# Low halves of the shares ahead of gate sum, squares and router weights on VectorE; POOL fetches first, then makes the norm

## The diff under test

On VectorE the four calls of `keep_low_shares` move ahead of the reciprocal of the gate sum, the sum of squares and the router weights; a drain that stood between lies behind them now. On POOL the norm, made from those squares, moves from its place ahead of the copy of `hn` to the end of the step, behind the fetch of a later tile's rows. No instruction is added or removed.

```diff
@@ POOL, step of the later layers
                 if k is not None or 0 <= off < T:
-                    after(pool, squares_s, n + 1)
-
-                    after(pool, lg_s, T + n)
-                    pool.tensor_tensor(norm[:, :], squares[:, :], powr[:, 0:1], ALU.pow).then_inc(norm_s, 1)
                     after(pool, h_norm, T + n + 1)
                     pool.sem_inc(taken, 1)
                     pool.tensor_copy(tile(hres, k, off), hn[:, :]).then_inc(h_kept, 1)
                 if k is not None or 0 <= off + 6 < T:
                     fetch(k, off + 6)
+                if k is not None or 0 <= off < T:
+                    after(pool, squares_s, n + 1)
+
+                    after(pool, lg_s, T + n)
+                    pool.tensor_tensor(norm[:, :], squares[:, :], powr[:, 0:1], ALU.pow).then_inc(norm_s, 1)
@@ VectorE, step of the later layers
                     dve.tensor_scalar(xn[:, :], tile(xres, k, off + 3), mv[:, 1, 0:1], root[:, 1:2],
                                       ALU.subtract, ALU.mult).then_inc(x_norm, 1)
+                if has(1 - E_LAG):
+                    for c in range(4):
+                        keep_low_shares(m + 1, (off + 1 - E_LAG) % 2, c)
                 dve.drain()
                 if has(-1):
                     dve.reciprocal(grec[:, :], gsum[:, :])
@@
                 dve.drain()
                 if has(-1):
                     dve.tensor_scalar(tile(rw, k, off - 1), gpr[:, :], grec[:, 0:1], None, ALU.mult)
-                if has(1 - E_LAG):
-                    for c in range(2):
-                        keep_low_shares(m + 1, (off + 1 - E_LAG) % 2, c)
-                if has(1 - E_LAG):
-                    for c in range(2, 4):
-                        keep_low_shares(m + 1, (off + 1 - E_LAG) % 2, c)
```

## The computation

```python
def _gating(hidden_states, sim_matrix, gates):
    logits = _l2norm(flat, -1) @ _l2norm(sim_matrix, 0) - jax.nn.sigmoid(gates)
    gated = jax.nn.relu(logits)
    ...
    masked = jnp.where(mask > 0, gated, -jnp.inf)
    return jax.nn.softmax(masked, axis=-1)
rw = _gating(hidden_states, sim_matrix, gates).reshape(b, t, E)
q = jnp.einsum('btc,ech,bte->bth', hidden_states, q_proj, rw)
k = jnp.einsum('btc,ech,bte->bth', hidden_states, k_proj, rw)
v = jnp.einsum('btc,ech,bte->bth', hidden_states, v_proj, rw)
...
attn = jax.nn.softmax(scores, axis=-1)
ao = jnp.einsum('bqk,bkh->bqh', attn, v)
out = jnp.einsum('bth,ehc,bte->btc', ao, o_proj, rw)
```

## Where the time went without the edit

| what | us |
|---|---|
| median of 3 runs (lowest, highest) | 2029.06 (2028.66, 2033.54) |
| the profiled execution, and its span | 2026.96, 2024.9 |
| PE busy in the span | 1695.2 (84%) |
| DVE busy | 1411.5 (70%) |
| ACT busy | 1165.3 (58%) |
| POOL busy | 1006.8 (50%) |
| PE busy in each 200 us from 1000 to 1800 | 192.66 to 192.82, granted clock 1.00 |
| POOL idle before the root (L682), of it until DVE veps (L1169) | 232.2, 232.1 |

### Profiler output for the unedited kernel

How to read it: one execution, slowest core, us unless ns; L and a number is a source line. 1 busy time by engine, 2 the same in 40 slices (tenths; PEclk the granted TensorE clock), 3 DMA queues, 4 the chain that set the end, 5 groups by cost and what they waited for, 6 DMA issues and landing times.

```text
span 2024.9 us, 53194 instructions
## 1 busy us (share of the span) xinstructions
PE 1695.2 (84%) x15277; PEld 1306.1 (65%) x15277; DVE 1411.5 (70%) x4591; ACT 1165.3 (58%) x3374; POOL 1006.8 (50%) x1504
## 2 busy tenths in 40 slices
PE   3976999980028986689999999999999999999996
PEld 2875888870017885567666667666676676666663
DVE  2786888867881112777887777877787777877762
ACT  2766888860003332356666666666666666666664
POOL 3222333330004444426766667666676667666454
PEclk9997999995559998599999999999999999999998
DMA  5000000000005463101111011101111011100000
GB/s 183 14 20 12 25 22 25 22 23 11 23 5 82 79 80 54 33 15 22 23 23 20 19 23 23 23 17 22 23 23 23 16 23 23 23 19 20 12 5 7
DMA packets 91187, 58.81 MB, mean 29 GB/s; under 512 B 16768, under 2 KB 82688, under 8 KB 91136
## 3 DMA queue, kind: packets, MB, share of 16 engines
q1 hardware_dynamic: 84480, 44.57, 7.6%
q0 software_dynamic: 6656, 13.64, 6.4%
HBM read 44.28 MB, written 13.89 MB: 29 GB/s over the span
## 4 chain that ended last, share of the span: by engine, by line
PE 55%; DVE 19%; issue 8%; DVEq 7%; ACT 4%; DMA 3%; POOL 2%; SPq 1%; POOLq 0%; ACTq 0%
PE psP L1607 14%; PE psO L1449 11%; PE psR L1441 7%; PE psS L1433 4%; DVE xsT L1094 3%; PE psS L1569 3%; DVEq L1215 2%; PE psS L1681 2%; ACT pT L1238 2%; PE psS L1629 2%; DVE arena L936 2%; PE psR L1579 2%; PE psO L1579 2%; DMA rows_in<-h_rows,token 2%; ACT arena L1341 1%
## 5 line engine op out<-in xcount | busy, mean ns | idle before, releaser
L1607 PE MATMUL psP<-w,xsT 128*128 128x384 f16 x3072 | 541.1, 326 | 2.3 <-ACT qkv L1355 2.3
L1607 PEld LDWEIGHTS psP<-w,xsT 128*128 128x128 f16 x3072 | 299.7, 98 | 185.5 <-issue 2.6
L712 POOL TENSOR_TENSOR arena<-arena 128x512 f32<-128x512 f32 x192 | 341.7, 1780 | 36.1 <-POOL arena L712 20.8
L1341 ACT ACTIVATE arena<-psS,rwz 128x128 f32<-128x128 f32 x1024 | 278.8, 401 | 85.2 <-PE psS L1681 79.5
L1238 ACT COPY pT<-psR 128x512 f32<-128x512 f32 x256 | 151.8, 593 | 160.7 <-PE psR L1441 160.4
L1449 PE MATMUL psO<-vx,pT 128*64 128x18 f32 x4096 | 241.4, 215 | 1.5 <-ACT pT L1238 1.5
L1449 PEld LDWEIGHTS psO<-vx,pT 128*64 128x64 f32 x4096 | 228.7, 141 | 5.4 <-issue 1.5
L659 POOL DMA_INDIRECT rows_in<-h_rows,token x80 | 75.7, 946 | 238.7 <-DVE token L1053 144.2
L776 DVE TENSOR_REDUCE mx<-psS 128x16 f32<-128x1024 f32 x128 | 156.7, 1224 | 52.6 <-PE psS L1433 45.4
L1441 PE MATMUL psR<-ident,es 128*128 128x128 f32 x1024 | 170.5, 291 | 14.7 <-ACT pT L1238 13.4
L1681 PE MATMUL psS<-wo,aoT 128*128 128x512 f16 x768 | 179.1, 384 | 0.9 <-DVE aoT L1219 0.9
(11 more groups left out here) (300 smaller groups left out, 3264.2 us busy)
## 6 DMA issues: line engine op xcount, KB each, us to landing
ctok<-in_ctx_dram SPq DMA_DIRECT2D x128, 64.0 KB, 1.8
vdup<-in_ctx_dram SPq DMA_DIRECT2D x128, 64.0 KB, 2.8
expert_rows<-rows_out SPq DMA_DIRECT2D x40, 128.0 KB, 2.0
h_rows<-hres SPq DMA_DIRECT2D x32, 128.0 KB, 1.8
arena<-in_L_ffn_W_dram SPq DMA_DIRECT2D x16, 256.0 KB, 4.2
out_dram<-result SPq DMA_DIRECT2D x64, 64.0 KB, 2.6
fetched<-expert_rows,fetch_row POOLq DMA_INDIRECT x128, 3.5
rows_in<-h_rows,token POOLq DMA_INDIRECT x80, 4.1
```

The costliest lines, as they stand in the source:

```text
L712: pool.tensor_tensor(z[:, 0:4, :], z[:, 0:4, :], z[:, 4 * c:4 * c + 4, :], ALU.add).then_inc(z_half, 1)
L1341: w = act.activation(z[:, e, :], psS[:, c, (e % 4) * DM:(e % 4 + 1) * DM], ACT.Copy, scale=rwz[:, off % 2, e:e + 1])
L1607: w = pe.matmul(psP[:, 0:3 * DM], xsT[:, buffer, x_part, e, :], w16[:, w_part, e, :], start=(e == 0 and part == 0), stop=(e == E1 - 1 and ...
```

## Expected

TensorE was taken to bound the later layers' loop; of a 0.62 us gap about 0.42 us stays won after 0.15 to 0.2 us of new wait, over some 60 steps 25 us: 2029 - 25 = 2004 us, range 1992 to 2023.

## Timing with the edit

Faster: a run takes 1.1% less time than it did.

The changed kernel took 2006.12 us (median of 4 runs, 2004.51 to 2009.47), against 2028.86 us for the kernel before in the same comparison (2028.4 to 2033.54): a ratio of 0.9885, 95% interval 0.9864 to 0.9905, so 1.15% faster. The profiled execution took 2009.47 us with a span of 2007.6 us.

A forecast was written before the change was run, and what follows sets the result against it.

The forecast's parts named there:

- The gap: TensorE's wait in front of the band products for VectorE's low halves, 0.62 us a step, can close whole.
- The part given back: The moved block delays VectorE's low half of aoT; TensorE's transposes of the probabilities wait 0.15 to 0.2 us a step.
- the one on POOL: POOL's norm, squares in, is used almost a step later; POOL idles 232.1 us, so its order costs and brings nothing.
- The way to the slower side: Low halves bound to ScalarE end no earlier; aoT's low half ends 0.93 us later: 2036 us; slower 0.05.

## Looking back

### Why the prediction was right, and where a step of it was wrong

**The gap closed.** The main cause of the measured gain: TensorE bounds these layers, and its one regular idle time, 0.62 to 0.69 us a step in front of the band products, was spent waiting for VectorE's low halves of the shares, which stood behind the gate sum, squares and router weights. With the low halves in front of that block this idle time is gone: before, the waits view had 36.2 us for it in 55 waits, and after it has 0.7 us in 2. The low halves were predicted to end 0.36 us before the product ahead of the band products does; they ended 0.44 us before it (1516.28, 1516.72).

Two details of this step were off, and they cancelled. The prediction had ScalarE's high halves hold VectorE back, so that the low halves would start 0.27 us behind the end of xn (1506.60 to 1506.87). They started 0.03 us behind it in one kind of step (1513.77, 1513.80) and 0.16 in the other (1495.94, 1496.10), against 0.93 us before, so most of the block's time was won. And the prediction let TensorE start at the end of the low halves. In the kernel before, where TensorE waited for them, it started 0.24 and 0.33 us behind that end in alternate steps (1510.00 to 1510.33 is one of the second kind); in the changed kernel it starts 0.28 and 0.33 us behind it (1516.28 to 1516.56, 1498.58 to 1498.91), with no idle time. The gap did close, but with almost nothing to spare: of the predicted 0.36 us in hand such a handoff would have left 0.03 us.

**The part given back was undersized.** The prediction had the moved block delay VectorE's low half of aoT, for which TensorE's transposes of the probabilities wait, and priced that new wait at 0.15 to 0.2 us a step. It measured 0.22 and 0.42 us in alternate steps, 0.32 on average, 17.5 us in 54 waits. The delay itself was put nearly right: from the end of the low halves to the start of aoT's low half 1.35 us (1509.35 to about 1510.7), measured 1.47 us in one kind of step (1516.28 to 1517.75) and 1.33 in the other (1498.58 to 1499.91). What makes the merge start later in every second step is open. The term that was left out is the handoff again: TensorE starts 0.14 us behind the end of aoT's low half (1518.10 to 1518.24, 1500.26 to 1500.40). The rest is that TensorE was ready for the transposes 0.03 to 0.09 us earlier than was put.

That this wait gives back part of the gain is borne out: with the router weights moved behind aoT's low half it was gone, and the kernel took 2000.0 us, 1.56% under the kernel before instead of 1.15%. The two intervals still touch (ratios of 0.9819 to 0.9869 and 0.9864 to 0.9905), but the step in the traces fell as well, from 17.77 to 17.59 us. That is 0.18 us of the 0.32; part of the rest is in the next waits: POOL's sum held ScalarE's weighting of the expert outputs up by 0.17 us, and TensorE stood 0.18 us ahead of the band products in every second step.

**The sum came out, in part by luck:** the omitted handoffs were not foreseen to leave the first gap closed, and the new wait is about twice what was put. Predicted were 0.42 us a step over some 60 steps, 25 us, 2004 us; the median is 2006.1 us, 22.7 us under the kernel before. Most steps gained 0.40 us (18.17 to 17.77), more than the 0.33 us that the old wait less the new one gives (0.65 less 0.32). A few long steps, whose cause is open, took some of it back, so that from the first to the last band product the profiled executions differ by 20.2 us, 0.32 us a step.

**The step that failed is the one on POOL.** The prediction said that the new place of POOL's norm "costs nothing and brings nothing", since POOL idles at its roots. Costing nothing is right: with the POOL part alone the kernel ran at 1.0011 of the kernel before. Bringing nothing is wrong in company with the other half: with VectorE's part alone, the norm left in its old place, it took 2116.1 us, 4.2% slower than before. The squares come 3.4 us later against TensorE's step (their start 3.55 us ahead of the band products before, 0.11 ahead after). A norm in its old place makes POOL, which works in order, wait 3.3 us a step for them (180 us in all), and the sum of the expert outputs behind it reaches ScalarE too late: ScalarE's weighting of the outputs then starts 2.89 us behind the start of TensorE's products instead of 0.86, and these 2.03 us are the 2.01 us by which the step grew. POOL's idle time at the roots lies after that sum and can't pay for a delay in front of it. In the changed kernel zsum ends 0.27 to 0.32 us before the weighting starts (1508.58 to 1508.84 in one step), and 0.12 us of that is the handoff, so the sum has only 0.15 to 0.2 us in hand.

**The way to the slower side** was not taken: the low halves did end earlier.

### What to carry to other kernels

When an operation is moved behind others on one engine, follow its results to the engines that consume them in order: the squares fed a norm that stood ahead of work with a tight deadline, and moving them without moving the norm would have turned a gain of 1.15% into a loss of 4.2%. Idle time of an engine is worth something only between the delayed work and its next deadline, not in the sum over the step. After a gap is closed, the next waits are a few tenths of a microsecond away (aoT's low half, then POOL's sum), so a per-step gain is to be read as the gap less the next wait. And an engine that waits starts somewhat behind the end of what it waits for, here 0.12 to 0.33 us by the pair of engines, so a margin smaller than that is none.

### What the runs showed that was not expected

Small slides decide whether VectorE and POOL collide: a merge of VectorE, which reads two operands from SBUF, that started under an add of POOL ended only behind the add's end. With aoT's low half in front of the two merges, a reorder that should have gained, the merges fell under POOL's adds, took 0.85 and 1.62 us on average instead of 0.37 us, and the kernel took 2133.7 us, with TensorE's granted clock at 0.91 instead of 1.00 (an estimate from the longer durations of two groups of its products, 64 us in all, puts about half of the loss on the clock); with one wait that holds POOL's norm and sum until the merges are done it took 2007.4 us. In the changed kernel the second merge starts only 0.24 us ahead of POOL's norm (1518.02 and 1518.26). In the slow one a second merge recorded 0.10 us ahead of the norm was still held, for 2.08 us in all, until the norm and the first add behind it were over:

```profile
1503.29 2.08 DVE L1220 SCALAR_TENSOR_TENSOR moe<-fetched,gate,moe 128x128 f32<-128x128 f32 x1 [0.18 <-issue]
1503.39 0.59 POOL L703 TENSOR_TENSOR norm<-squares,powr 128x1 f32<-128x1 f32 x1
...
1503.95 1.26 POOL L713 TENSOR_TENSOR arena<-arena 128x512 f32<-128x512 f32 x1
```

A held instruction shows as a long one, not as idle time: the view of waits doesn't name such a collision, and the mean duration of a group does. The view of waits can also name the wrong releaser where two end close together. With POOL's norm and sum held back and nothing else changed, it named TensorE's products in most steps, while from 1040 to 1700 us ScalarE started 0.12 us behind the end of POOL's sum in every one. A start that keeps one distance from the end of an operation tells more than the name.
